# Image tokens fused on two halves of TensorE's rows, first attention and normalisation sums over 128 rows, four text sums in a row

### What is the reference?

```python
# image tokens: three levels of patches in Hilbert order, 256 tokens per image
outs = [_level(x, idx, W, b, p, GP) for idx, W, b, p in Ws]          # each level: rows @ W.T + b, 64 wide
outs = [outs[0]] + [_interp_linear(o, n_tokens) for o in outs[1:]]   # levels 1 and 2 spread to 256 tokens
y = jnp.concatenate(outs, axis=-1)                                   # 3 x 64 = 192
h_img = y @ Wf.T + bf                                                # the fuse
# text: triples of tokens through two small layers, then
flat = x[:, 1]; flat = flat.at[:-1].add(x[1:, 0]).at[1:].add(x[:-1, 2])
h_txt = _ln(hs + aux, norm_g, norm_b)                                # hs: flat, cut to 77 tokens
h = jnp.concatenate([h_img, h_txt], axis=1)                          # 4 x 333 x 192
h = h + attention(_layernorm(h))     # 12 heads of 16, input rounded to 8 bits, softmax by exponent bits
h = h + experts(_layernorm(h))       # 16 experts, capacity 2/16, and a shared one
...                                  # a second layer, not touched
```

### What does the change do?

The image tokens' fuse input is laid out as two halves of the batch on partitions 0 to 63 and 64 to 127 (weights and biases are held twice), and the fuse's matmuls alternate between the halves; VectorE evicts one half's result and ScalarE the other's. The sums of both normalisations in the first layer, and the projections, values and output of the first attention, contract over 128 rows, of which 32 are set to zero. The sums of all four texts are issued before the first pair is turned. The diff, without the lines that only rename or add a signal:

```diff
@@ -95,7 +95,7 @@
         self.h, self.cen, self.sq = (t[0:Q, :, :] for t in (self.h_all, self.cen_all, self.sq_all))
         self.x = sb("x", [Q + 1, C, N])
         self.rstd = sb("rstd", [128, NBLK * 4])
-        self.mean_w = sb("mean_w", [Q, Q])
+        self.mean_w = sb("mean_w", [128, Q])
         self.ones = sb("ones", [128, 128])
         self.konst = sb("konst", [128, KCOLS])
         self.vec = sb("vec", [Q, len(VECS), C])
@@ -177,7 +177,7 @@
                         pe.wait_ge(std, j - BANKS + 1)
                     for c in range(C):
                         last = nc.tensor.matmul(ps[0:Q, j % BANKS, 0:blk], m.mean_w[:, :],
-                                                src[0:Q, c, j * blk:(j + 1) * blk], start=c == 0, stop=c == C - 1)
+                                                src[:, c, j * blk:(j + 1) * blk], start=c == 0, stop=c == C - 1)
                     last.then_inc(mean, 1)
 
                 def spread_block(j):
@@ -315,13 +315,15 @@
         t2 = sb("tok_t2", [Q, B, 128])
         o1 = sb("tok_o1", [64, B * 64])
         o2 = sb("tok_o2", [16, B * 64])
-        y = sb("tok_y", [64, 3, B * 256])
+        y = sb("tok_y", [128, 3, B * 128])
         w0 = sb("tok_w0", [48, 64])
         w1 = sb("tok_w1", [Q, 2, 64])
         w2 = sb("tok_w2", [Q, 8, 64])
-        wf = sb("tok_wf", [64, 3, D])
-        bl = sb("tok_bl", [64, 3])
+        wf = sb("tok_wf", [128, 3, D])
+        bl = sb("tok_bl", [128, 3])
         ps = m.ps
+        FUSE = (4, 0)
+        fused = lambda v, c: m.h[:, c, :].rearrange("p (b s) -> p b s", s=SEQ)[:, 2 * v:2 * v + 2, 0:IMG_TOK]
         with signals(nc, "tok", "weights", "repacked", "t0", "t1", "t2", "c0", "c1", "c2", "lvl",
                      "o12", "y12", "yc", "fused") as (
                 s_w, s_r, s_t0, s_t1, s_t2, s_c0, s_c1, s_c2, s_y0, s_o12, s_y12, s_yc, s_f):
@@ -370,24 +372,26 @@
                     last.then_inc(s_o12, 1)
                     for v in range(2):
                         pe.wait_ge(s_c0, v + 1)
-                        nc.tensor.matmul(ps[0:64, 6 + v, :], w0[:, :], t0[:, v * 512:(v + 1) * 512],
+                        nc.tensor.matmul(ps[64 * v:64 * v + 64, 6, :], w0[:, :], t0[:, v * 512:(v + 1) * 512],
                                          start=True, stop=True).then_inc(s_y0, 1)
 
                     pe.wait_ge(s_yc, 2)
                     for lvl, o, mk, rows in ((2, o2, "m2", 16), (1, o1, "m1", 64)):
                         for b in range(B):
+                            r = 64 * (b // 2)
                             last = nc.tensor.matmul(
-                                ps[0:64, 2 * (lvl - 1) + b // 2, (b % 2) * 256:(b % 2) * 256 + 256],
+                                ps[r:r + 64, 2 * (lvl - 1), (b % 2) * 256:(b % 2) * 256 + 256],
                                 o[:, b * 64:(b + 1) * 64], m.k(mk, rows), start=True, stop=True)
                         last.then_inc(s_y12, 1)
-                    pe.wait_ge(s_yc, 8)
-                    for v in range(2):
-                        for c in range(C):
-                            for lvl in range(3):
-                                last = nc.tensor.matmul(ps[0:Q, 4 + 2 * v + c, :], wf[:, lvl, c * Q:(c + 1) * Q],
-                                                        y[:, lvl, v * 512:(v + 1) * 512],
+                    pe.wait_ge(s_yc, 5)
+                    for c in range(C):
+                        for lvl in range(3):
+                            for v in range(2):
+                                r = slice(64 * v, 64 * v + 64)
+                                last = nc.tensor.matmul(ps[0:Q, FUSE[v] + c, :], wf[r, lvl, c * Q:(c + 1) * Q], y[r, lvl, :],
                                                         start=lvl == 0, stop=lvl == 2)
-                            last.then_inc(s_f, 1)
+                                if lvl == 2:
+                                    last.then_inc(s_f, 1)
 
                 @block.scalar
                 def _(act):
@@ -397,14 +401,10 @@
                         act.wait_ge(s_t0, 4 * (v + 1))
                         nc.scalar.copy(t0[:, v * 512:(v + 1) * 512], ps[0:48, 2 + v, :]).then_inc(s_c0, 1)
 
-                    for v in range(2):
-                        for c in range(C):
-                            act.wait_ge(s_f, 2 * v + c + 1)
-                            for b in range(2):
-                                at = (2 * v + b) * SEQ
-                                nc.scalar.activation(m.h[:, c, at:at + IMG_TOK],
-                                                     ps[0:Q, 4 + 2 * v + c, b * 256:(b + 1) * 256],
-                                                     ACT.Identity, bias=m.vec[:, VC["tok_bf"], c:c + 1])
+                    for c in range(C):
+                        act.wait_ge(s_f, 2 * c + 1)
+                        nc.scalar.activation(fused(0, c), ps[0:Q, FUSE[0] + c, :].rearrange("p (b t) -> p b t", b=2),
+                                             ACT.Identity, bias=m.vec[:, VC["tok_bf"], c:c + 1])
 
                 @block.vector
                 def _(dve):
@@ -418,15 +418,16 @@
                     dve.wait_ge(s_o12, 2)
                     nc.vector.tensor_copy(o2[:, :], ps[0:16, 4, 0:B * 64]).then_inc(s_yc, 1)
                     nc.vector.tensor_copy(o1[:, :], ps[0:64, 5, 0:B * 64]).then_inc(s_yc, 1)
-                    for v in range(2):
-                        dve.wait_ge(s_y0, v + 1)
-                        nc.vector.tensor_scalar(y[:, 0, v * 512:(v + 1) * 512], ps[0:64, 6 + v, :],
-                                                bl[:, 0:1], None, ALU.add).then_inc(s_yc, 1)
+                    dve.wait_ge(s_y0, 2)
+                    nc.vector.tensor_scalar(y[:, 0, :], ps[:, 6, :], bl[:, 0:1], None, ALU.add).then_inc(s_yc, 1)
                     for k, lvl in enumerate((2, 1)):
                         dve.wait_ge(s_y12, k + 1)
-                        for v in range(2):
-                            nc.vector.tensor_scalar(y[:, lvl, v * 512:(v + 1) * 512], ps[0:64, 2 * (lvl - 1) + v, :],
-                                                    bl[:, lvl:lvl + 1], None, ALU.add).then_inc(s_yc, 1)
+                        nc.vector.tensor_scalar(y[:, lvl, :], ps[:, 2 * (lvl - 1), :], bl[:, lvl:lvl + 1], None, ALU.add)\
+                            .then_inc(s_yc, 1)
+                    for c in range(C):
+                        dve.wait_ge(s_f, 2 * c + 2)
+                        nc.vector.tensor_scalar(fused(1, c), ps[0:Q, FUSE[1] + c, :].rearrange("p (b t) -> p b t", b=2),
+                                                m.vec[:, VC["tok_bf"], c:c + 1], None, ALU.add)
 
 
 SLOTS = ([("qkv", 0), ("qkv", 1), ("qkv", 2), ("up", 0), ("up", 1), ("qkv", 3), ("up", 2), ("qkv", 4), ("up", 3),
@@ -743,6 +744,7 @@
                             pe.wait_ge(s_set, 6)
                         for b in (2 * e, 2 * e + 1):
                             sums(b)
+                    for e in range(2):
                         pe.wait_ge(s_n3, e + 1)
                         turn(lambda r: v.xf[:, 2 * e + r, :], WS, 2, s_t4, (s_done, C * (e + 1)))
 
@@ -906,7 +908,10 @@
                                                 AX.X, ALU.add).then_inc(s_cx, 1)
 
                     nc.vector.memset(x[Q:Q + 1, 0, :], 1.0).then_inc(s_ones, 1)
-                    nc.vector.memset(m.mean_w[:, :], 1.0 / D)
+                    nc.vector.memset(m.mean_w[0:Q, :], 1.0 / D)
+                    nc.vector.memset(m.mean_w[Q:128, :], 0.0)
+                    nc.vector.memset(m.h_all[Q:128, :, :], 0.0)
+                    nc.vector.memset(m.cen_all[Q:128, :, :], 0.0)
                     nc.vector.memset(m.ones[:, :], 1.0)
                     dve.wait_ge(s_ids, 16)
                     link(nc.vector.tensor_scalar(v.kbias[:, :], v.tri[:, :], 0.0, None, ALU.is_gt))
@@ -974,12 +979,12 @@
 
 
     nc, ps = m.nc, m.ps
-    xq = m.cen
+    xq = m.cen_all
     with ExitStack() as ctx:
         sb = lambda n, s, d=F32: ctx.enter_context(nc.sbuf_tensor(n, s, d))
-        wqk = sb("a0_wqk", [Q, 2, C, HC * 128])
-        wv = sb("a0_wv", [Q, C, D])
-        wo = sb("a0_wo", [Q, C, D])
+        wqk = sb("a0_wqk", [128, 2, C, HC * 128])
+        wv = sb("a0_wv", [128, C, D])
+        wo = sb("a0_wo", [128, C, D])
         bqk = sb("a0_bqk", [128, 2, HC])
         bv = sb("a0_bv", [Q, C])
         bo = sb("a0_bo", [Q, C])
@@ -993,11 +998,11 @@
         cx = sb("a0_cx", [128, 2, SEQ])
         rd = sb("a0_rd", [RT, ST, HQ])
         cr = sb("a0_cr", [RT, 2, ST, D])
-        cn = sb("a0_cn", [Q, C, SEQ])
+        cn = sb("a0_cn", [128, C, SEQ])
         pf = p[:, :, :, :, :].bitcast(F32)
         FRONT, WEIGH, CTX, MISC = 0, 2, 4, 6
 
-        layer_norm(m, "a0_ln", m.h, m.x, *LN_ALL, 1e-5, loads=(
+        layer_norm(m, "a0_ln", m.h_all, m.x, *LN_ALL, 1e-5, loads=(
             (wqk[:, :, :, :], m.d["a0_wqk"]), (wv[:, :, :], m.d["a0_wv"]), (wo[:, :, :], m.d["a0_wo"]),
```

(27 more changed lines are left out.)

### What did one profiled run look like?

The page is one execution under the profiler, slowest core; times in us unless marked ns, Lnnn a source line. Parts: engine busy times, 40 slices in busy tenths (PEclk is TensorE's granted clock), DMA queues, the critical chain, the costliest instruction groups (busy, mean ns, idle before and its releaser), DMA issues. The chain is left out here.

```text
span 1035.1 us, 13411 instructions
## 1 busy us (share of the span) xinstructions
PE 859.3 (83%) x5050; PEld 612.9 (59%) x5050; DVE 424.2 (41%) x1036; ACT 311.5 (30%) x616; POOL 241.9 (23%) x222
## 2 busy tenths in 40 slices
PE   4869999977969999998889659999926987955996
PEld 2657777764354344443454358888824755745995
DVE  4933555223042355453259812322212245662332
ACT  2243455521111254544232101111102443431332
POOL 4477000000000000000002343465330122243443
PEclk9769999966555599999659869999976888967999
DMA  4992000000100000000112844575142400016772
GB/s 124 282 281 55 8 1 1 1 0 16 34 2 1 0 1 1 1 2 1 36 38 71 352 168 154 173 273 159 16 96 91 183 10 8 17 48 201 222 222 84
DMA packets 47891, 88.89 MB, mean 86 GB/s; under 512 B 8741, under 2 KB 36765, under 8 KB 45780
## 3 DMA queue, kind: packets, MB, share of 16 engines
q1 hardware_dynamic: 35988, 75.71, 22.6%
q0 software_dynamic: 10384, 11.30, 4.9%
q10 hardware_dynamic: 1456, 1.02, 0.4%
HBM read 64.92 MB, written 23.07 MB: 85 GB/s over the span
## 5 line engine op out<-in xcount | busy, mean ns | idle before, releaser
L1241 DVE TENSOR_REDUCE a_neg<-ps 111x2 f32<-111x666 f32 x72 | 61.4, 853 | 86.1 <-PE ps L1144 86.1
L1182 ACT ACTIVATE a_p<-ps 111x666 int32<-111x666 f32 x72 | 52.3, 727 | 83.3 <-PE ps L1156 83.3
L1144 PE MATMUL ps<-a_k,a_q 32*111 32x333 f32 x288 | 67.0, 545 | 10.4 <-DVE a_neg L1241 10.3
L1156 PE MATMUL ps<-a_q,a_k 32*111 32x333 f32 x288 | 64.0, 522 | 2.3 <-ACT a_p L1182 2.0
L1609 ACT ACTIVATE ex_silu<-ps 128x501 f32<-128x501 f32 x32 | 18.9, 590 | 148.1 <-PE ps L1564 148.1
L1556 PE MATMUL ps<-ex_xa,ex_w 128*128 128x167 f32 x384 | 60.5, 315 | 2.1 <-DVE ex_hidden L1628 1.5
L1556 PEld LDWEIGHTS ps<-ex_xa,ex_w 128*128 128x128 f32 x384 | 57.5, 196 | 4.5 <-DVE ex_xb L1621 2.4
L1075 PE MATMUL ps<-cen,a_wqk 96*128 96x333 f32 x96 | 48.3, 598 | 8.0 <-DVE cen L1218 8.0
L1410 POOL MEMSET y_rows<- 111x2304 f32 x1 | 2.0, 2018 | 218.0 <-POOLq L133 218.0
L1628 DVE TENSOR_TENSOR ex_hidden<-ex_silu,ps 128x501 f32<-128x501 f32 x32 | 21.6, 677 | 71.1 <-ACT ex_silu L1609 69.8
L2238 ACT ACTIVATE h<-ps,l_bw 128x128 f32<-128x128 f32 x108 | 29.9, 376 | 66.4 <-PE ps L2127 66.4
(11 more groups left out here) (326 smaller groups left out, 1798.9 us busy)
## 6 DMA issues: line engine op xcount, KB each, us to landing
ex_w<-in_e_gu SPq DMA_DIRECT2D x16, 1152.0 KB, 11.2
slot_x<-txt_zeros SPq DMA_DIRECT2D x5, 2470.0 KB, 27.0
l_bw<-in_e_w SPq DMA_DIRECT2D x18, 675.0 KB, 4.2
ex_w<-in_e_d SPq DMA_DIRECT2D x16, 576.0 KB, 8.1
l_we<-in_e_w SPq DMA_DIRECT2D x8, 576.0 KB, 7.6
l_bx<-slot_x SPq DMA_DIRECT2D x18, 130.0 KB, 3.6
txt_w<-in_txt_w SPq DMA_DIRECT2D x4, 576.0 KB
y_rows<-y_rows SPq DMA_DIRECT2D x2, 999.0 KB
```

Source lines behind the costliest of these rows:

```text
L1144: last = nc.tensor.matmul(ps[0:RT, FRONT + i, 0:SEQ], q[r, n % 4, t * RT:(t + 1) * RT], k[r, n % 4, :], start=True, stop=True)
L1156: last = nc.tensor.matmul(ps[0:RT, WEIGH + i, 0:SEQ], k[r, n % 4, t * RT:(t + 1) * RT], q[r, n % 4, :], start=True, stop=True)
L1182: nc.scalar.activation(p[:, n % 2, t, 2 * pair:2 * pair + 2, :], ps[0:RT, WEIGH:WEIGH + 2, 0:SEQ], ACT.Relu, bias=127.0 * MANT, scale=LOG2 ...
L1241: nc.vector.tensor_reduce(neg[:, n % 2, t, 2 * pair:2 * pair + 2, DH], ps[0:RT, FRONT:FRONT + 2, 0:SEQ], AX.X, ALU.max, negate=True).then_ ...
```

### What were the times without the change?

| what | value |
|---|---|
| time, median of 3 runs | 1037.8 us (1023.19 to 1038.19) |
| the profiled execution's own time | 1036.91 us |
| its span in the trace | 1035.1 us |
| TensorE busy | 859.3 us, 83% |
| VectorE, ScalarE, GpSimd busy | 41%, 30%, 23% |
| granted TensorE clock, mean | 0.845 |
| clock 214 to 238 us (end of text) | 0.52 |
| clock 238 to 252 us, 252 to 268 us (image tokens) | 0.73, 0.62 |
| clock 268 to 287 us, 287 to 310 us (fuse, normalisation) | 0.51, 0.56 |
| clock 310 to 362 us, 362 to 485 us (first attention) | 0.54, 1.00 |

### Did it help?

New time over old: 0.9627, so faster.

The changed kernel takes 997.39 us, median of 4 runs (991.04 to 1001.29), against 1037.99 us of the kernel before (1023.19 to 1043.29): a ratio of 0.9627, 95% interval 0.9579 to 0.9674. The span of the profiled execution is 997.0 us, the mean granted clock 0.883 where it was 0.845.

A forecast was written before the change was run, and what follows sets the result against it. TensorE, mostly at half clock, was taken as the bottleneck from the text stage's end to mid first attention; -2.8 - 12 - 2.5 - 4 - 5 + 0.3 = -26 us gave 1012 us, range 994 to 1028.

The forecast's parts named there:

- Text: Text sums: issuing all four first covers TensorE's 2.32 us wait for the first pair's normalisation, about -2.8 us.
- The chain of level sums and evictions ahead of the fuse: Image tokens, before the fuse: the shorter chain of level sums and evictions gives another -2.5 us.
- The fuse: Image tokens' 24 fuse instructions: overlapping halves and a clock rising on the way, 20.79 us to 8.5 us, -12.
- The first normalisation: Entered with the clock up: -3 us in its mean matmuls and about -1 in the matmuls behind, -4 together.
- The attention's ramp: First attention's 52 us at mean clock 0.54: 128-row projections may raise the clock earlier, -5 us, between nothing and 12.
- The memsets: Two larger memsets in VectorE's idle time at the start: at most +0.3 us.
- the second normalisation: Second normalisation: already ran at full clock, so no gain was forecast.
- The strongest way to the other side: Zero rows don't lift the clock, fuse stays half rate, later stages lose full-clock stretches: 1026 us, within 2% (0.36).

### Why was the prediction right, and where it fell short?

The main cause, as measured: TensorE was the bottleneck here at half clock with part of its rows in use, and using all of them both let two matmuls run at once and brought the clock up. In the fuse, 24 instructions took 20.79 us on 64 rows at a clock of 0.50 throughout, 13.14 us when 64 rows of zeros were added, and 7.09 us as two real halves side by side. The first attention took 200.1 us from its first projection on with 96 rows and 189.9 us with 128, with 0.53 and 0.78 of full clock in its first 50 us. The new image-token stage alone, put into the otherwise unchanged computation, takes the kernel to 1018.3 us against 1036.77 (ratio 0.9801, interval 0.974 to 0.9863); the 128-row attention alone to 1022.23 us (0.9909, 0.9863 to 0.9956). The whole change gave 0.9627, 997.39 us. The prediction said 1012 us, 994 to 1028, with 0.62 on faster by over 2%: the direction and the range held, the gain was 40.6 us in the medians where 26 were forecast. Between the two traces it is 38.1 us, 12 more than the sum; 5.2 of these lie in the attention, 3.5 in stretches that the sum left out, 1.7 in the fuse and 1.3 in the first normalisation.

1. Text: covering the wait for the first pair's normalisation was to give 2.8 us; the stretch from the first sums to the image tokens went from 18.26 to 15.24 us, 3.0. Right; in the two runs that issued the sums in pairs again it took 18.3 us.

2. The chain of level sums and evictions ahead of the fuse was to give 2.5 us; 19.28 became 16.85 us, 2.4. Right in this trace, with luck: in six other executions the same new chain took 13.2 to 13.3 us (four) and 16.6 to 16.9 us (two). In the short ones TensorE waited 0.4 to 0.7 us for the last of the stage's inputs where it waited 2.4 us in the changed kernel's first trace, and the level matmuls behind that wait took 3.75 us in place of 5.38.

3. The fuse: about 12 us by overlap of two row groups and a clock that rises on the way, to 8.5 us; it went from 20.79 to 7.09 us, and to the next stage 13.7 us were gained. Mechanism right, size slightly low: the clock was still up when the shorter chain reached the fuse, fell within its first microsecond and was up again by 256 us, 0.76 in the mean. Both parts are shown. With rows of zeros and no overlap the same 24 instructions took 13.14 us, with the clock at 0.50 for the first 5.32 us and at 1.00 for the other 7.82; with 64 rows alone they took 20.79 us at 0.50 throughout. With the clock at 1.00 from start to end, as it was in three executions, the two halves side by side took 5.39 us. One after the other they would take about 10.4 us at that clock, an estimate: half of the 20.79 us at half clock, which the run with zeros bears out, whose last 18 or so took about 0.43 us each. So at one and the same clock the overlap saves nearly half. By that ratio the 13.14 us of the zeros would become 6.8 us, an estimate as well: overlap accounts for about all of the 6 us between the fuse with zeros and the changed one. The Trainium skill, "TensorE: Matmul & The Clock Gate", Part 3, says that matmuls on separate row groups of the array run concurrently. The traces agree: 24 such instructions took 5.39 us at full clock, 0.22 us each, where 0.43 us each were needed one after the other.

4. The first normalisation was to give 4 us; it gave 5.25 (20.80 to 15.55). The reason given, that the stage is entered with the clock up, holds for this trace: the mean matmuls took 4.69 us at a clock of 1.00. It isn't enough in general. In three executions the fuse had ended at full clock as well, and the clock fell during the mean matmuls, which then took 6.38 us: two with 96 rows and one with 128. The stage took 16.9 to 20.8 us in four traces with 96 rows in its means and 15.6 to 17.2 us in six with 128; those ranges overlap, and the share of the rows here is not shown.

5. The attention's ramp was the mis-sized term: 5 us forecast, "somewhere between nothing and 12", 10.2 measured (200.07 to 189.89 us from the first projection to the second normalisation). The doubt was whether the query-key matmuls between the projections would hold the clock down. They don't at first: behind the first eight projection instructions the clock is up, 1.00 from 290 to 302 us. Then it does fall, to 0.50 from 304 to 312 us, and is up for good only from 324 us on, in all a mean of 0.78 over the first 50 us in place of 0.53. The gain needs no shorter fuse ahead of it: with the old, slow fuse kept and 128 rows in the attention alone the stage took 189.3 us. With 96 rows it is not that the clock can't rise. Four executions showed 0.53, 0.60, 0.68 and 0.72 and 192.5 to 200.1 us, and three of the four had the same early rise. With 128 rows six executions showed 0.78 to 0.86 and 186.2 to 189.9 us. What differs is when the half clock ended for good: about 39, 46, 51 and 53 us behind the first projection with 96 rows, about 39 us in five executions and 28 us in one with 128, where the five had a short rise in between as well. So the rows of zeros make sure of what 96 rows reach late or by chance. The single trace of before showed the poorest case of the four and is the only one with 96 rows behind the old fuse; the typical gain of this term is nearer to 7 us (mean of the four, 196.0, less mean of the six, 189.1). Whole kernels say the same: five further rounds of each gave 1005.41 us with the attention back at 96 rows and 998.06 us as changed, though the two intervals overlap.

6. The memsets were to cost at most 0.3 us: they take 2.28 us each at the start, in time that VectorE waited before, and the first text transposes start at 14.59 us where they started at 14.31. Right.

7. Not in the sum: the second normalisation and all behind it were 2.5 us shorter, and the text ahead of the sums 0.9 us. Nothing in the change but the memsets, which cost time, reaches the latter; runs of one kernel differ by far more (1023.19 to 1043.29 us before).

The strongest way to the other side, that rows of zeros don't lift the clock, is refuted by the fuse with zeros (13.14 against 20.79 us), and the 128-row attention alone speaks against it too. The Trainium skill, "TensorE: Matmul & The Clock Gate", Part 1, has the clock depend on how busy TensorE was of late. The fuse of before differs: TensorE was busy there without a gap for 20.79 us and the granted clock stayed at 0.50. The measurement decides: how long the engine is busy is not all that counts, and between 64 and 128 rows in use the number of rows counts too.

What stays open: why 96 rows bring the clock up sooner in one execution than in another, why it falls during the first normalisation in some and not in others, and how firmly the rows of zeros act, as one trace alone has them in the fuse.

### What carries over to other kernels?

Where TensorE is the bottleneck and its granted clock reads 0.50 although it is busy, look at the rows that its matmuls use. Filling them, with a second independent piece of work if there is one and with zeros if not, shortened a 24-instruction stretch from 20.79 to 7.09 and to 13.14 us. From 64 rows to 128 the effect was large; from 96 to 128, in the attention, it was 2.6 to 13.9 us between any two traces, in a stage of 186 to 200 us, and in the normalisation it couldn't be told from chance. Put such padding where a long run at half clock stands in the profile; the second normalisation, which already ran its mean matmuls at full clock (4.69 us before and after), had little to gain.

### What did the runs show of the hardware that was not expected?

Rows of zeros were enough to bring the clock up in the one trace that has them in the fuse (13.14 us against 20.79 us for the same instructions), while 20.79 us of uninterrupted matmuls on 64 rows were not, in either of the two traces with that fuse. And matmuls issued as two blocks of 12, one block on rows 0 to 63 and then one on rows 64 to 127, overlapped where the blocks met: 6 and 7 of them in 2 us where 3 and 4 had been, at the same half clock, over some 4 us.
